# New order of all steps in an attention block with a ternary gate, and one run of zero products in place of three

**Profile.** One profiled execution on the slowest core, in us unless ns is written; L12 is line 12 of the kernel. 1 busy time (PEld: TensorE's weight loads), 2 busy tenths in 40 slices (PEclk: granted clock), 3 DMA queues, 4 the chain that ended last, 5 costly groups with the idle time before them and its releaser, 6 DMA issues.

```text
span 348.5 us, 6543 instructions
## 1 busy us (share of the span) xinstructions
PE 334.7 (96%) x2114; PEld 164.9 (47%) x2114; DVE 261.5 (75%) x733; ACT 200.9 (58%) x282; POOL 81.6 (23%) x131
## 2 busy tenths in 40 slices
PE   7999998998999999999999999999999999999983
PEld 7566677564344453444434444434344343443431
DVE  1788797788488879998998899998989987501016
ACT  3456523128456765345666674856757578998710
POOL 3033525223223322103201102105022020420421
PEclk9999999899599999999999999999999999999999
DMA  8710154000216222302200002113201201040003
GB/s 267 252 37 3 18 97 68 3 6 1 49 33 218 39 47 49 52 1 49 39 10 4 3 0 51 23 28 55 87 0 28 53 3 36 0 157 0 2 0 120
DMA packets 11967, 17.32 MB, mean 50 GB/s; under 512 B 2400, under 2 KB 4192, under 8 KB 11936
## 3 DMA queue, kind: packets, MB, share of 16 engines
q1 hardware_dynamic: 10592, 16.26, 19.4%
q10 hardware_dynamic: 1344, 0.66, 0.6%
HBM read 8.26 MB, written 2.36 MB: 30 GB/s over the span
## 4 chain that ended last, share of the span: by engine, by line
PE 83%; issue 8%; ACT 3%; DVE 2%; POOL 2%; POOLq 0%; DVEq 0%; ACTq 0%
PE bank L890 18%; PE bank L856 15%; PE bank L874 13%; PE bank L824 13%; PE bank L907 10%; PE bank L934 5%; PE bank L795 3%; PE bank L845 2%; PE bank L898 2%; ACT probs L608 1%; DVE bank L711 1%; POOL x_ring L544 1%; PE bank L803 1%; PE bank L865 1%; PE bank L833 1%
## 5 line engine op out<-in xcount | busy, mean ns | idle before, releaser
L608 ACT ACTIVATE probs<-bank 128x1024 f32<-128x1024 f32 (+2 forms) x160 | 145.6, 938 | 66.3 <-PE bank L874 65.5
L711 DVE CUSTOM_DVE_ANT_0 bank<-bank,causal 128x128 f32<-128x128 f32 (+3 forms) x256 | 118.4, 522 | 24.6 <-PE bank L856 24.1
L706 DVE TENSOR_REDUCE m_neg<-bank 128x2 f32<-128x1024 f32 x64 | 77.1, 1223 | 8.4 <-PE bank L856 7.8
L890 PE MATMUL bank<-probs,v_all 128*32 128x512 f32 (+3 forms) x768 | 78.0, 499 | 0.0
L537 POOL TENSOR_SCALAR_AFFINE_SELECT probs<-probs 128x512 f32<-128x512 f32 x64 | 40.5, 636 | 158.4 <-ACT probs L608 158.4
L856 PE MATMUL bank<-kst,qst 48*128 48x512 f32 (+3 forms) x384 | 67.3, 393 | 2.8 <-ACT probs L608 1.3
L874 PE MATMUL bank<-qst,kst 50*128 50x512 f32 (+3 forms) x384 | 67.8, 393 | 1.6 <-DVE m_neg L711 0.8
L874 PEld LDWEIGHTS bank<-qst,kst 50*128 50x128 f32 x384 | 35.5, 189 | 44.8 <-issue 42.5
L856 PEld LDWEIGHTS bank<-kst,qst 48*128 48x128 f32 x384 | 34.8, 187 | 43.5 <-issue 40.7
L824 PE MATMUL bank<-w_qkv,xnT 128*128 128x256 f32 (+1 forms) x128 | 47.2, 506 | 0.9 <-ACT xnT L568 0.9
L711 DVE DVE_READ_ACCUMULATOR2_ANT m_neg<- 128x1 f32 x256 | 36.3, 142 | 0.0
(11 more groups left out here) (67 smaller groups left out, 222.1 us busy)
## 6 DMA issues: line engine op xcount, KB each, us to landing
x_ring<-L_attn_x SPq DMA_DIRECT2D x16, 256.0 KB, 2.9
qst<-q_high SPq DMA_DIRECT2D x64, 64.0 KB, 2.3
qst<-q_low SPq DMA_DIRECT2D x32, 64.0 KB, 2.3
out<-x_ring SPq DMA_DIRECT2D x8, 256.0 KB, 2.1
w_qkv<-L_attn_Wq SPq DMA_DIRECT2D x4, 256.0 KB, 5.5
probs<-L_ffn_weight SPq DMA_DIRECT2D x1, 1024.0 KB, 8.9
w_qkv<-L_attn_Wo SPq DMA_DIRECT2D x1, 1024.0 KB, 5.3
qst<-m_home SPq DMA_DIRECT2D x32, 8.0 KB
```

Of the source, the lines that this page charges most:

```text
L608: act.activation(to, pair_view(b, p, w), ACT.Exp, scale=SM_SCALE).then_inc(exp_done, 1)
L706: dve.tensor_reduce(to, pair_view(b, p, w), AX.X, ALU.max, negate=True).then_inc(max_taken, 1)
L711: last = dve.tensor_tensor_reduce(scores, scores, causal[:, W - w:W], -1.0, -LOWEST, ALU.add, ALU.min, accum_out=to[:, i, r:r + 1])
L890: last = pe.matmul(bank[j * 2 * HD:(j + 1) * 2 * HD, ACC_BANK, W - w:W], v_all[:, g, kt, :], probs[:, r % PROBS, j, W - w:W], start=(kt == ...
```

**Starting point.**

| | before |
|---|---|
| median of 3 runs | 346.37 us |
| the profiled execution: its own time / its span | 350.19 us / 348.5 us |
| mean granted clock of TensorE | 0.98 |
| PE busy | 334.7 us (96%), 2114 matmul records |
| PEld (weight loads) busy | 164.9 us (47%) |
| DVE busy | 261.5 us (75%) |
| ACT busy | 200.9 us (58%) |
| POOL busy | 81.6 us (23%) |

**Task.**

```python
x, Wq, Wk, Wv, Wo, weight = ...          # x 1x1024x512, all float32
xn = (x - mean(x)) / sqrt(var(x) + 1e-5)
q = rope(heads(xn @ Wq, 32))             # 32 heads of 16
k = rope(heads(xn @ Wk, 8))              # 8 key heads, each shared by 4 query heads
v = heads(xn @ Wv, 8)
scores = where(causal, lowest, q @ k.T / sqrt(16))
ctx = softmax(scores) @ v
s = ctx @ Wo
scale = mean(abs(weight), groups of 128 inputs)
w_q = scale * (+1 where weight/scale > 0.5, -1 where < -0.5, else 0)
out = x + s * silu(xn @ w_q.T)
```

**Modification.**

`KEEP` had three runs of zero products: 15 on 128 rows at the start, while the first tile of x is fetched, then 8 and 10 on 64 rows at the second and third `z` of TensorE's string. Now there is only the first. The strings of all five engines and the string of bank pairs are written anew, with the same steps in each; only `z` has two fewer. Within one kind of step the sequence of tiles, blocks and chunks is as it was. No function changes. The diff, with most of the strings cut:

```diff
-KEEP = (15, 8, 10,)
+KEEP = (15,)
 ...
 ORDER = {
-    "PE": "zxpppppppxppxppppxppppxpppxppqpppxppkxppqpppkqppppqkppppppkpppMMpppqzkMzMMwMkMMMqppppMMrpwpMMpppwppp"
-          "MMrpqpppkMwMSMqSMSMSVSSVMrSMlSMSlMSVVSMMllSMMVVrMSbSVVSMSlSMMlMSlMlMMVrSVSbMSVVrSMSVSMbVMMSVVSkMSbSM"
 ...
-          "MSoSMVSMSVSMSVrMSVVMMSVSMbSSMVSSMVSMSVSSMVSSSMVVVSSSbVSrSSVVmSSSooSSVVSSSVoSVVmSSSVbVSSoooSSSVVmSSSo"
-          "ooVVVVmbomoomommooo",
+    "PE": "zxppppppxppppxpppxpppxppppxpqpppppxkxppqppppkqppppqkpppppkppppMMpppMqkMMMwkqMMMpppprMMwpMwppprMpppMM"
+          "qpppppkMwMMSqSMMSSVSSMrVMMSlSSlMSVVSMMllSMMVVSMVrVSbSMSlMMSlMMSllMVSMrVSMVVMSbSSMVSrMMVVSbVSMkMSbSSr"
 ...
+          "MMVSMSVSMSVSMSVVrMMSVSMSbMSVSSMVSMSVSSMVSSSMVVVSSSbVSrVSSmVSSooSSSVVSSSVVVmSSVbSSVoSSSooVSSSVmSSSooo"
+          "VVVVmbmooomoommoo",
 ...
-UNIT = ("0121020212200220120210121210220210210210120212012021021021201201021021012021022012102012102210210120"
+UNIT = ("0102101020011021021201202201221201210212102012102120102102102102012102012210210202102102102120120120"
 ...
```

More of the change, by code:

```diff
@@ L127 @@
[L127 to L132, removed]
@@ L133 @@
-    "POOL": "rrrqrqrrqsqsrrkskkkkskkkkkkksskkkkkskkkskkkkkkkkskkkkskkkkskkkskkkkskaakkskakkkskkkkkkaskkkkkaakkkaa",
-    "SP": "ffffllllsslslsxwxlslslssllslsslslloxxsslxsosooxxxoooo",
-}
-UNIT = ("0121020212200220120210121210220210210210120212012021021021201201021021012021022012102012102210210120"
-        "2102110212012021021201020121012021010212012101210210210212012010121021210210120210212012102101201201"
-        "2010210121020120102120102102012021012101201202102210210212012012012102021021012021021021020121021012"
-        "021021021020102120120210210201102102")
+    "PE": "zxppppppxppppxpppxpppxppppxpqpppppxkxppqppppkqppppqkpppppkppppMMpppMqkMMMwkqMMMpppprMMwpMwppprMpppMM"
+          "qpppppkMwMMSqSMMSSVSSMrVMMSlSSlMSVVSMMllSMMVVSMVrVSbSMSlMSlMMSllMVSMrVSMVVMSbSSMVSrMMVVSbVSMkMSbMSSr"
+          "VMMSllMMSllMSVSSMVrVMMSlMSVMMMlllSMVVSMSbVMMMlllMMlSSVSMbSMVSSMVVrMMMlllSMVMMSlMSVSMbSVVMMSlSMllMMSl"
+          "SMVSMSVrMSMVSMVSMbSVMMSllSSMVVMSMlSMVlMSMVSSVMSMmMSMrVSMVbSMMooSMMoMSoSMVMSSVSMVSMVrSMmMSMVMSbSVMSMo"
+          "SMVMMSVMSoMMSooMSSVSMrVSMMVSMVmSMVSMVSMSbMSVMMSVSMoSMMooMSVMSSoSMMVVVrMSMmSMVSMbSMVMMSoMSoMSoSMSVMSo"
+          "MMSVMSVSMSVSMSVVrMMSVSMSbMSVSSMVSMSVSSMVSSSMVVVSSSbVSrVSSmVSSoooSSSVVSSSVVVmSSVbSSVoSSSooVSSSVmSSooo"
+          "VVVVmbmooomoommoo",
@@ new lines @@
+    "ACT": "dnxddnxdndxnvdsxdnxnnxqdvnxxvsqkkqvsqskvksqvkswkqrwwrvqskwvEEqEEEErEEEEEDgsEErEEEEDEgrEEEDEErEEEDkEE"
+           "ErEEgEEErDEEgEEEDgEEEEEErDEEgEEEEDEEgEEErEEEEEEEEEDgEEEEmErEEEEEEEEErEDEmEEEEEEEEEErEEDEmEEEEEEEEEEE"
+           "rEDEmEEEEEEEEEEEEEEDrEEEEEEEEEEEEEDEEErEEmEEEEEEEEEDmEEEEEEEEEmEEEDmmmmm",
+    "DVE": "mimmiimmiRimmikiRmciqsRsskqRqkqkRskMMRMMqkMMMMqMMMMRMMqMkRMMMMMqMMMMMMMgMMbMMMMMgMMMbMMMbkMMbMMMMMMg"
+           "MMMMMMMMgMbMMMMMgjMMbMMMMMMMgMMbMMMjMMMgMMMMMbMMMMMMjMgMMMMMMbMMMMMMMjfMMMMMMbMMMMMMMMMjfMMMMMMMMbMM"
+           "MMMMjMfMMMMMMMbMMMMMMMMMjMfMMMMMMMMMjbbfbffbfffaaffaa",
@@ new lines @@
+    "POOL": "rrqrqrrrqsqsrrkskkkkkkskkkkkskskkkkskkkskkkkkkkskkkkkskkkkskkkskkkskkkaakkskakkkskkkkkskkkkaaakkkkaa",
+    "SP": "ffffllllsslslxxslswlslsslslsllsslslxxoosolssoxxxxoooo",
+}
+UNIT = ("0102101020011021021201202201221201210212102012102120102102102102012102012210210202102102102120120120"
+        "1202210121202101201021012010210210201021021201202102102102100122012012021012102102010121021002012102"
+        "1021020121021012010201120210210210212012010212012102010212010210210120212012011022101202102101201201"
+        "210120120110212012102120121010201201")
```

**Forecast.** TensorE was taken to bound the kernel nearly everywhere, busy for 334.7 of 348.5 us. From 346.4 us, 3.0 us for the zeros and 1.7 us for the clock were subtracted, giving 341.7 us, range 337.5 to 347.

**Outcome.** The kernel now needs 2.6% more time.

The changed kernel takes 356.7 us (median of 4 runs, 353.71 to 358.79) against 347.44 us before (4 runs, 346.3 to 349.07): 1.0257 times the time, 95% interval 1.0153 to 1.036. It is slower by some 9 us. The execution that was profiled took 358.79 us, its span is 357.1 us and the mean granted clock of TensorE 0.958 (before 350.19, 348.5 and 0.98).

A forecast was written before the change was run, and what follows sets the result against it.

The forecast's parts named there:

- Taken off for certain are the two later runs of zero products: TensorE's zeros, 1.98 and 2.01 us in the chain of waits: 4.0 us off, 1 us returning as waiting, 3 us gained.
- strongest way to the other side: Too little TensorE work from 50 to 60 us, a longer first dip, a new 4.7 us dip: about 351 us; over 1% slower 0.10.
- the first sparse stretch: Where TensorE waits for VectorE, before the clock dip from 60 to 70 us; filling it was to gain 1.7 us.
- The clock term: Work missed through TensorE's lowered clock from 60 to 70 and 85 to 95 us, 6.4 us together; 1.7 us to be gained.
- The second dip: Clock at 0.56 and 0.50 from 85 to 95 us, behind the last projection; expected to stay, near 4.7 us.
- In the rest only neighbours change places: The remaining part of the kernel, where TensorE is nearly full already; no gain or loss was counted.

**Why the prediction was wrong.**

The prediction was 341.7 us, 4.7 us faster, with 347 us as the upper end; measured were 356.7 us, 1.0257 times the time before (1.0153 to 1.036).

The clock withholds (1 - mean granted clock) times the span; both that and the times are medians over the executions of a kernel. Within one kernel an execution with 1 us more withheld took some 0.7 us more (fitted over 66 executions), so the time less 0.7 times the withheld time is used here as an estimate of the time with the clock up.

**The main cause of the outcome.** The zeros taken away gave back through the clock more than they had cost, and the order found anew is slower by itself. The way from before to after has two steps that were measured. The old order without the two later runs of zeros took 350.5 us against 347.7 us, 2.8 us more: some 2 us less of work and waiting, but 6.8 us more withheld (5.2 to 12.0). From there to the changed kernel, all of it the new order, it is 350.5 to 356.7 us. So the order is the larger part, 6.2 of 9.0 us, though the interval of the changed kernel leaves it some 3.6 us to either side. With the clock up the order costs an estimated 6.9 us (342.1 to 349.0), and 1.0 us less is withheld. With only the strings of the first 79 us new, and without the later zeros, the kernel took 350.5 us, no more than the old order without them: 3.7 us more with the clock up, by the same estimate, and 5.2 us less withheld. With only the strings behind them new, and the zeros kept, it took 352.2 us, 4.6 us more than before: 3 us with the clock up and 2.3 us more withheld.

**"Taken off for certain are the two later runs of zero products", 4.0 us less 1 us of waiting.** As load this was right in kind and somewhat too large: the estimate from the runs is 1.9 us, and in the profiled runs TensorE's idle time rose by 1.7 us (13.8 to 15.5) where 1 us was allowed. The failed step is that the zeros were counted as load alone, in a sum in which the clock stood as a separate term with a gain. In the profiled run without them TensorE was busy for 2.87 of 5 us from 50 to 55 us and the half clock came 7.6 us earlier, at 54.1 us, for 10.2 us in place of 3.4 us. That run lost no more than before in all, as its second half-clock stretch was as much shorter; over ten runs the median withheld was 6.8 us higher. The prediction had this as its strongest way to the other side, at 3 us for the first stretch and 4.7 us for a new one.

**"The new string spreads projections among the early max steps, which fills the first sparse stretch", 1.7 us gained.** The clock term is the second that failed. With the zeros gone TensorE was still busy for 8.46 of 10 us from 50 to 60 us (8.96 us before, of which 4 us were zeros), but VectorE was busy for 9.68 us of them, and from 55 to 60 us TensorE had only 3.46 us of work. In the profiled run, the slowest of four, the half clock held for 27.3 us in place of 13.7 us; the medians of withheld time are 11.0 and 5.2 us. The letters of one string show what stands beside what, not when.

**"The second dip stays, near its 4.7 us."** It stayed, and held for 13.7 us in place of 10.2 us. The 4.7 us were added up only to 95 us; before, the half clock lasted to 95.8 us, so 5.1 us were withheld there, and 6.8 us in the changed kernel. With the old first part and the new rest it held for 10.2 us, so its greater length is not the rest's alone; what it hangs on is not settled.

**"In the rest only neighbours change places; I count nothing."** This term, put at nothing, missed the most. With the first 79 us as before and only the strings behind them new, the kernel took 352.2 us against 347.7 us. In the profiled executions of the two, which had half-clock stretches of the same lengths, the part behind the join took 273.9 us in place of 271.1 us. From 110 to 310 us TensorE was idle for 1.25 us more there, in waits of under 0.5 us each.

**What was not in the sum: the strings of the engines that feed TensorE.** VectorE's string, which the diff also changes, has two steps of signs in a row, ahead of the low parts of tile 1's keys and queries. While GpSimd worked beside them all but the first instruction took 1.53 to 2.03 us in place of 0.68 us, and TensorE, full from 20 to 40 us before, lost 3.3 us there: 2.2 us for the keys and 1.2 us for a tile of normalised x. With the keys alone moved ahead of the second of these steps TensorE waited 2.0 us for the queries, and the kernel took 356.2 us. With keys and queries moved ahead it took 353.4 us (its runs of before 350.0 us), and the wait near 37 us was down to 0.25 us. This one place is thus worth about 3 us by the medians, within intervals that overlap; 1.4 us of waiting came back behind it, on GpSimd. These waits alone do not explain the loss: an execution of the same strings up to 83.8 us, with the same wait of 2.2 us, was through them 5.9 us sooner, with no half clock in it up to there.

**What stays open.** Why the clock fell in one execution and not in another of the same strings. What in the later strings costs the rest of its 3 us. Zeros put back into the new order gave 354.7 us on two runs and 357.7 us over four, not to be told from 356.7 us. And the new later strings by themselves cost 1.1%, the new first part without the zeros 0.7%, both together 2.6%: the other 0.7% lies in how they meet, or in the scatter of the clock.

**What to carry to other kernels.**

Take filler work for TensorE as two terms, its load and the clock that it holds up, and price its removal by both; here they were about 2 us off and, with 6.8 us more withheld, nearly 5 us on. Do not put a reordering at nothing because only neighbours change places: here the later strings alone cost 4.6 us. When all strings are written anew, read the strings of the feeding engines first, and look for a long step that was put ahead of a short one on which the bound engine waits; moving one such step helps only when the next one waited for is moved too. And split every run into withheld time and the rest before two orders are compared, but do not take the split at its face: here 1 us withheld went with 0.7 us of time, and of the 5.6 us that full-clock time laid to the new first part no difference was left in the time itself (350.5 us with the new first part and with the old one, both without the later zeros).

**What the hardware showed that was not expected.**

**The clock falls in one run and not in the next.** Over 19 runs of the kernel before, the mean granted clock lay between 0.979 and 0.991, and the time between 346.2 and 350.1 us. Identical strings up to the last but one turn of keys (which ends at 83.8 us in the changed kernel) had half-clock stretches at 40.3 and 60.8 us in one profiled run and none before 84.6 us in another, through a wait of 2.2 us in both; the second reached that turn 5.9 us sooner. The Trainium skill, page "TensorE: Matmul & The Clock Gate", section "What's actually happening", says that the chip's watch on TensorE's activity runs freely and does not start anew with a kernel; this scatter agrees with it. The profile of a single run therefore does not say which order has the better clock.

**VectorE is held up by GpSimd, but not in every instruction.** Most of those with two inputs in SBUF were drawn out while GpSimd ran one of its own: `shift` from 0.16 to 1.54 us beside a GpSimd sum of 1.54 us, the low part of the keys from 0.42 to 1.25 us, a sign from 0.68 to 2.03 us. Those with one input in PSUM were not: in the kernel with keys and queries ahead, `q_low` took 0.68 us at 34.79 us, within a GpSimd instruction that ran from 34.54 to 35.99 us. The rows of `shift` (changed kernel) and of `q_low`, each with GpSimd's:

```profile
17.34 1.54 DVE L648 SCALAR_TENSOR_TENSOR shift<-mean_var,rstd 128x1 f32<-128x1 f32 x1
34.79 0.68 DVE L694 TENSOR_TENSOR q_low<-bank,q_high 128x512 fp32r<-128x512 f32 x1
34.54 1.45 POOL L512 TENSOR_TENSOR probs<-probs 128x512 f32<-128x512 f32 x1
```

The Trainium skill, page "SBUF — State Buffer", section "Who interferes with whom", says that a VectorE instruction with two SBUF inputs contends with a GpSimd instruction that reads SBUF, and that one with at most one does not (outside the two-port modes); these rows agree with both halves. It is not always VectorE that is longer: a sign that began with GpSimd's instruction (31.51 and 31.50 us) kept its 0.68 us, and GpSimd's took 1.58 us in place of the 1.04 us that it took in the kernel before at 34.82 us. An order that counts 0.68 us for a step of signs wherever it stands comes out wrong by up to 1.35 us an instruction.
